# A selective-scan kernel: two of sixteen dB products per channel block move from GpSimd to VectorE

### Which function is being tuned?

```python
A = -jnp.exp(A_log)                                   # (4096, 16)
xp = jnp.einsum('bld,rd->blr', xn, x_proj_w)          # -> dt_in, B, C
dt = softplus(einsum('blr,dr->bld', dt_in, dt_proj_w) + dt_proj_b)
dA  = jnp.exp(dt[..., None] * A)
dBx = dt[..., None] * B[:, :, None, :] * xn[..., None]
def step(h, inp):
    dA_t, dBx_t, C_t = inp
    h = dA_t * h + dBx_t
    return h, jnp.einsum('bdn,bn->bd', h, C_t)        # 16 states n
y = scan(step) + D * xn                               # over 2048 time steps
out = x + y + router_ffn(xn)
```

### What does the change do?

Products 14 and 15 of every block, lines 465 to 471, go to VectorE. They take the branch that was there already for it, so they stand in VectorE's stream with pair m0 = 12: behind the outputs of states 10 and 11 and ahead of the scans of states 12 and 13. Products 1 to 13 stay on GpSimd. The scans of states 14 and 15 wait for VectorE's own count in place of GpSimd's, and so do the writes of `u_sb` two blocks later. Nothing else moves.

```diff
@@ unpiped start of a block
                 if g >= 2:
                     V.wait_ge(pe.h, m_ytr.get(g - 2, 0))
-                    if USE_GPSIMD:
+                    if (g - 2, N - 1) in m_gp:
                         V.wait_ge(gp.h, m_gp[(g - 2, N - 1)])
+                    elif (g - 2, -(N - 1)) in m_gp:
+                        V.wait_ge(dve.h, m_gp[(g - 2, -(N - 1))])
@@ products of states m0+2, m0+3
                     k = n + 2
                     if 4 <= k < N:
-                        if k < NGP:
+                        if k < NGP - 2:
                             G.wait_ge(dve.h, m_scan[(g, k - 4)])
                             gi = G.tensor_tensor(
@@ waits of the scans
                     if n == 0:
                         V.wait_ge(dve.h, m_u[g])
-                    elif n < NGP:
+                    elif (g, n) in m_gp:
                         V.wait_ge(gp.h, m_gp[(g, n)])
                     elif (g, -n) in m_gp:
                         V.wait_ge(dve.h, m_gp[(g, -n)])
@@ preparation of the next block
                     if (g - 1, N - 1) in m_gp:
                         V.wait_ge(gp.h, m_gp[(g - 1, N - 1)])
+                    elif (g - 1, -(N - 1)) in m_gp:
+                        V.wait_ge(dve.h, m_gp[(g - 1, -(N - 1))])
```

### What did one profiled run look like?

How to read it: one execution, slowest core, us unless ns; L and a number is a source line. 1 busy time by engine, 2 the same in 40 slices (tenths; PEclk the granted TensorE clock), 3 DMA queues, 4 the chain that set the end, 5 groups by cost and what they waited for, 6 DMA issues and landing times. The chain is left out here.

```text
span 3577.7 us, 24022 instructions; the slowest of 8 cores (3554.2 to 3577.7 us)
## 1 busy us (share of the span) xinstructions
PE 342.5 (10%) x1312; PEld 159.6 (4%) x1312; DVE 2846.8 (80%) x3054; ACT 985.9 (28%) x2334; POOL 2305.0 (64%) x1798
## 2 busy tenths in 40 slices
PE   0500000000050000000005000000000500000000
PEld 0200000000020000000002000000000200000000
DVE  3659989988556998988954789988985388989888
ACT  0023333333002333333300333333330033333333
POOL 0048888888205888888810688888880078888887
PEclk9955555555575555555557555555555755555555
DMA  5030000000202000000021200000002200000000
GB/s 154 2 105 12 12 12 12 12 12 12 97 21 86 12 12 12 12 12 12 12 97 39 68 12 12 12 12 12 12 12 97 75 33 12 12 12 12 12 12 15
DMA packets 96295, 108.95 MB, mean 30 GB/s; under 512 B 11060, under 2 KB 76724, under 8 KB 93752
## 3 DMA queue, kind: packets, MB, share of 16 engines
q1 hardware_dynamic: 96120, 107.42, 10.4%
HBM read 90.33 MB, written 17.05 MB: 30 GB/s over the span
## 5 line engine op out<-in xcount | busy, mean ns | idle before, releaser
L489 DVE TENSOR_TENSOR_SCAN p<-p,hst,db_sb 128x512 f32<-128x512 f32 x1024 | 1281.2, 1290 | 180.4 <-POOL db_sb L466 175.1
L424 ACT ACTIVATE p<-dt_sb,a_sb 128x512 f32<-128x512 f32 x1024 | 702.5, 690 | 999.6 <-DVEq L493 763.8
L466 POOL TENSOR_TENSOR db_sb<-u_sb,arena 128x512 f32<-128x512 f32 x768 | 957.1, 1270 | 0.0
L512 POOL TENSOR_TENSOR h_all<-h_all 128x512 f32<-128x512 f32 x512 | 666.8, 1302 | 421.7 <-DVEq L509 421.1
L506 DVE TENSOR_TENSOR h_all<-p,arena 128x512 f32<-128x512 f32 x1024 | 664.3, 687 | 0.0
L393 POOL TENSOR_TENSOR db_sb<-u_sb,arena 128x512 f32<-128x512 f32 x12 | 14.9, 1266 | 785.3 <-DVEq L387 785.3
L600 PE MATMUL p<-idf,y_sb 128*128 128x128 f32 x256 | 69.6, 427 | 2664.9 <-DVEq L579 2664.9
L561 POOL TENSOR_TENSOR db_sb<-u_sb,arena 128x512 f32<-128x512 f32 x180 | 290.9, 1641 | 46.4 <-DVEq L557 46.4
L520 POOL TENSOR_TENSOR h_all<-h_all 128x512 f32<-128x512 f32 x192 | 244.2, 1272 | 0.0
L457 ACT ACTIVATE hst<-p 128x1 f32<-128x1 f32 x896 | 144.7, 162 | 200.4 <-DVEq L509 200.4
L171 DVE TENSOR_REDUCE cols<-arena 128x1 f32<-128x4096 f32 x16 | 69.6, 4412 | 122.0 <-DMA arena<-x 122.0
(11 more groups left out here) (75 smaller groups left out, 945.3 us busy)
## 6 DMA issues: line engine op xcount, KB each, us to landing
arena<-x SPq DMA_DIRECT2D x16, 2048.0 KB
arena<-bcs SPq DMA_DIRECT2D x128, 256.0 KB
xres<-xh SPq DMA_DIRECT2D x256, 64.0 KB
out<-outsb SPq DMA_DIRECT2D x256, 64.0 KB, 1.8
arena<-wcat SPq DMA_DIRECT2D x1, 3584.0 KB
h_all<-dtw SPq DMA_DIRECT2D x1, 1024.0 KB
wsb<-bcs SPq DMA_DIRECT2D x4, 256.0 KB
h_all<-eb SPq DMA_DIRECT2D x1, 512.0 KB
```

Of the source, the lines that this page charges most:

```text
L424: m_da[n] = act.inc(A.activation(pda[:], dt_sb[:, dsl], AF.Exp, bias=0.0, scale=a_sb[:, dc * N + n : dc * N + n + 1]))
L466: gi = G.tensor_tensor(db_sb[:, (k & 3) * TB : (k & 3) * TB + TB], u_sb[:, dsl], arena[:, k * TB : (k + 1) * TB], Op.mult)
L489: V.tensor_tensor_scan(psc[:], pda[:], db_sb[:, (n & 3) * TB : (n & 3) * TB + TB], hst[:, dc * N + n : dc * N + n + 1], Op.mult, Op.add)
L512: gi = G.tensor_tensor(h_all[:, m0 * TB : (m0 + 1) * TB], h_all[:, m0 * TB : (m0 + 1) * TB], h_all[:, (m0 + 1) * TB : (m0 + 2) * TB], Op.add)
```

### What were the times without the change?

| | |
|---|---|
| time, median of 3 runs | 3578.43 us (3567.4 to 3579.27) |
| profiled execution | 3579.26 us, span of the slowest core 3577.7 us |
| spans of the 8 cores | 3554.2 to 3577.7 us |
| VectorE (DVE) busy | 2846.8 us, 80% |
| GpSimd (POOL) busy | 2305.0 us, 64% |
| ScalarE (ACT) busy | 985.9 us, 28% |
| TensorE (PE) matmul busy | 342.5 us, 10% |
| scans, line 489 | 1024, 1281.2 us busy, VectorE idle before them 180.4 us, 175.1 of it until GpSimd's product (line 466) |
| GpSimd products, line 466 | 768 (12 per block), 957.1 us busy, mean 1270 ns |

### Did it help?

Slower: a run takes 5.7% more time than it did.

The kernel with the change took 3773.4 us (median of 8 runs, 3771.31 to 3779.06), against 3569.31 us for the kernel before (median of 8 runs). The ratio is 1.0568, 95% interval 1.0555 to 1.058: 204 us slower, where the prediction had 3634 us (it added 57 us to 3578.43 us, the median of the first three runs of before). The profiled execution's span on its slowest core is 3775.7 us, and the spans of the eight cores lie between 3758.5 and 3775.7 us.

A forecast was written before the change was run, and what follows sets the result against it. VectorE was taken to pace each block's tail, after waits for GpSimd; contended products make scan 14 0.9 us late, 57 us over 64 blocks, giving 3635 us. Forecast 3634 us, range 3595 to 3655 us.

The forecast's parts named there:

- The step that late in a block GpSimd is behind: Before scans 12 and 14 of each block: VectorE waits 1.16 us each for GpSimd; the move returns at most 1.16 us.
- The step that VectorE's products meet GpSimd's: Ahead of scan 12: VectorE's two products run beside GpSimd's products 12 and 13, both on SBUF, and both engines slow.
- the term for the two products: Ahead of scan 12: VectorE's two products take 1.67 + 1.60 us, so scan 12 starts 2.1 us late.
- the prediction's sum: Over all 64 blocks: scan 14 and the tail come 0.9 us late in each, 57 us in all, so 3635 us.
- The strongest way to the other side: Ahead of scan 12: products keep 0.69 us, scan 14 starts 1.0 us early, about 3516 us; chance of faster 0.13.

### Why was the prediction wrong: right on the side, short on the wait?

The main cause. Moving the two products made the kernel 204 us slower (3773.4 against 3569.31 us), because they read two SBUF operands on VectorE just when GpSimd is in a back-to-back run of four operations on SBUF. In 59 of the 64 blocks of the slowest core VectorE's first product ended only when that whole run was over: it took 5.0 to 5.35 us and not 0.68 us. With the products' u read from a copy in PSUM, and the products left where they were, the kernel took 3491.73 us, 75 us faster than the kernel before on the same chip (3566.84 us). With GpSimd's operations separated by waits for their own predecessors it took 3622.82 us.

Point by point:

- The step that late in a block GpSimd is behind, and that VectorE stands idle for 1.16 us before the scans of states 12 and 13 and again before those of 14 and 15, held. The second wait went: scan 14 follows scan 12 after 3.63 us (2351.30 to 2354.93 us) where it was 4.88 us before, and VectorE's idle time before all scans fell from 180.4 to 32.8 us.
- The step that VectorE's products meet GpSimd's and that the two engines hold each other up was right, and so was its condition: the scans and the output scaling, with one input in PSUM, kept 1.29 and 0.69 us beside GpSimd. The run with u in PSUM shows it on the very products: 1.28 us for both, beside GpSimd's undisturbed run. That both engines read the same u is not the cause: with the change VectorE waited on through GpSimd's two sums, which read and write `h_all` alone.
- The step that failed is the term for the two products. The prediction took it from the tail of the block, the stretch behind its last scans, where the engines take turns operation by operation (1.75 us for VectorE's product, 1.53 us for GpSimd's sum), and put 1.67 + 1.60 = 3.27 us; the 1.60 us stood in none of its rows. It measured 5.86 us from the first product's start to scan 12 (2345.44 to 2351.30 us). Scan 12 came 4.6 us later in its block and not 2.1 us, scan 14 by 4.63 - 1.25 = 3.4 us and not 0.9 us (the 1.25 us are the second wait that went). The period of a block, between the same instruction of one block and the next, went from 43.95 to 47.28 us.
- Turns do cost what the prediction had. Where they were taken, as in the first block of the first time tile, scan 12 came 3.27 us after the first product's start, and the period was 44.9 us in three of these blocks: what the prediction had for all blocks (43.95 + 0.9 us). With turns forced in every block, by GpSimd's waits, the kernel took 56 us more than before (3622.82 against 3566.84 us), where the prediction's sum had 57 us. But in most blocks turns did not come. (The sum gave 3635 us, the forecast 3634 us.)
- The sum with the right term: 59 blocks at 47.28 - 43.95 = 3.33 us and 5 blocks at about 1 us give 201 us, against 204 us measured.
- What decides how long VectorE waits is the length of GpSimd's run. With two operations in it (the two sums held back until VectorE's products were done) the pair took 3.50 us and the kernel 3627.22 us. With five operations (one product moved and the other left with GpSimd) a single product took 6.55 us and the kernel 3807.74 us: half the moved work cost more than all of it.
- The strongest way to the other side, products of 0.69 us beside GpSimd and about 3516 us, was a sound account of what the move gives without the conflict. The run with u in PSUM is that case. It came out lower, at 3491.73 us. Two such products cost VectorE 1.24 us from start to start and so fill the old wait without a remainder, where this account had 0.2 us left over in each of 64 blocks: the gain was 75 us and not 62 us. The other 12 us lie in the kernel before, 3566.84 us on that chip against the 3578.43 us that it started from.
- The range was drawn around one way of taking turns. What was left out is that the timeline of before showed VectorE, with two SBUF inputs, only beside a GpSimd operation that had a gap ahead of it or had itself been held up. The sum of the tail that VectorE's product 0 met, for instance, starts behind a wait for GpSimd's own result, 0.14 us after the operation before it. Behind that sum GpSimd stood idle for 0.76 us, so the run that VectorE waited out was one operation long:

```profile
2291.18 4.86 POOL L561 TENSOR_TENSOR db_sb<-u_sb,arena 128x512 f32<-128x512 f32 x3 [0.76 <-DVEq L557]
```

VectorE's product ended 0.55 us behind the sum (2290.97 against 2290.42 us), just as product 14 did behind the fourth operation. No row of before showed VectorE arriving, with two SBUF inputs, in the middle of GpSimd's steady 1.22 us rhythm.

The Trainium skill, in "SBUF — State Buffer", section "SBUF: two separate sides", says that VectorE and GpSimd share a pair of SBUF ports as an exclusive lock, that a VectorE operation with two SBUF inputs needs it against a GpSimd operation that reads SBUF, and that whichever starts first has it for the whole instruction. This case's traces agree on who conflicts: two SBUF inputs, up to 5.35 us with the change; one SBUF and one PSUM input, 0.69 us at most for the same products. On how long, the measurement goes beyond one instruction, and it decides here: VectorE waited out four instructions of GpSimd (5.34 us), and five (6.55 us).

What stays open: why VectorE gets in after one operation in 2 to 6 blocks of each core, and beside GpSimd's three products in the tail, though these follow each other with the same overlap of some 0.04 us. The short blocks are largely the same ones on all cores (the first of the first tile on seven of the eight). The offset of VectorE's arrival behind the start of GpSimd's product does not tell them from the long ones: on the slowest core it was 0.12 to 0.14 us in four of the five short blocks and 0.44 us in the fifth, 0.12 to 0.15 us in 56 of the long ones and 0.46 to 0.50 us in the other three. That separation of GpSimd's operations restores the turns is shown; that VectorE stays shut out because GpSimd's next operation is already queued is only argued.

### What carries over to other kernels?

Before an elementwise operation is moved to VectorE, look at what GpSimd does at the place where it will stand, and count the operations that follow each other there without a gap: with two SBUF inputs the price was the rest of that run in nine blocks of ten here, and not one turn. Move it to where GpSimd is idle, give it a PSUM operand, or break GpSimd's run. Only the PSUM operand made this kernel faster than before (3491.73 against 3566.84 us); with the run broken it stayed 56 us slower, as turns cost time too. And an engine's busy time can be waiting: compare the shortest and the longest duration of one and the same instruction (0.68 and 5.35 us here) before believing that it works.

### What did the runs show of the hardware that was not expected?

- GpSimd keeps VectorE out over several instructions: VectorE's product took 2.90 us over two, 5.34 us over four, 6.55 us over five, each 1.22 us of GpSimd's from start to start.
- It does so without being slowed: its products beside the waiting VectorE keep 1.22 us from start to start, while with turns they stretch to some 1.7 us. A GpSimd row without a stretch is therefore no sign that there is no conflict.
- Waits of GpSimd for its own previous operation, which put a gap of about 0.14 us where the operations overlapped by 0.04 us, brought 151 us back here (3773.4 to 3622.82 us), as they let the other engine in.
